# Broadcasts of two units moved ahead of PE's long blocks, and three gate products moved from VectorE to ScalarE and GpSimd

### Which function is being tuned?

```python
x_in, x_gate = split(einsum('bhwc,ec->bhwe', xp, in_proj_w))      # 96 -> 2 x 192
x_act = silu(conv2d_3x3(x_in))                                    # depthwise, as B*H*W tokens
# _mamba(x_act):
xm, z = split(einsum(u, in_w));  xm = silu(conv1d_3(xm) + b)
dt_r, Bm, Cm = einsum(xm, xp_w);  dt = softplus(dt_r @ dt_w + dt_b)
h = exp(dt * A) * h + (dt * x) * B        # per token, 192 channels x 16 states
y = (einsum(h, C) + xm * D) * silu(z)
ym = einsum(y, out_w)                     # 192 -> 192
# outside:
ym = ym * silu(x_gate)                    # the gate product
out = einsum(ym, out_proj_w)              # 192 -> 96
```

### Which lines change?

The two matmuls that broadcast units 9 and 13 are issued at the end of unit 8 and unit 12 of PE's program, ahead of the output projection (unit 8) and of the z and gate projections (unit 12); the first step-size product of unit 8 goes ahead of both. The three gate products of a run leave DVE: ACT copies the mixed rows from PSUM to an SBUF tile (`dx`, or `xh` in the drained run), and Pool multiplies that by the gate. PE's second mixing product waits for the ACT copy, the output projection for the last Pool product.

```diff
--- before.py
+++ after.py
@@ -290,7 +290,8 @@
         DX = Steps(sem("pool_dtx"), "x0 x1 rest0 x2 rest1 lo0 rest2 lo1 lo2")
         XC = Steps(sem("act_xc"), "hi0 hi1 mid0 hi2 mid1 mid2")
         PEQ = Steps(sem("pe_post"), "mo0 mo1 mo2 op0 op1")
-        DVQ = Steps(sem("dve_post"), "yg0 yg1 yg2")
+        MOC = Steps(sem("act_mo"), "mc0 mc1 mc2")
+        GQ = Steps(sem("pool_post"), "yg0 yg1 yg2")
         ACQ = Steps(sem("act_post"), "ot0 ot1")
 
         def filter_banks(run, par):
@@ -298,6 +299,10 @@
             if run == 1:
                 return ps_x[:, 1, 0, :], ps_x[:, 1, 1, :], ps_x[:, 0, 0, :]
             return bank_a, bank_b, ps_y[:, par, :]
+
+        def mixed(r, n):
+
+            return dx[:, n, :] if r < RUNS else xh[:, n, 0:TC]
 
         def all_runs(eng, body):
 
@@ -470,6 +475,17 @@
                             if k == 2:
                                 ins.then_inc(PE.sem, 1)
 
+                AHEAD_OF_BLOCK = (9, 13)
+
+                def broadcast(r, s):
+
+                    tile, m = s // 8, s % 8
+                    wait(pe, h_ready, r * UN + s - 1)
+                    for j in range(2):
+                        ins = mm(ps_x[:, s % 2, j, :], xsel[:, 2 * (m % 2) + j, :], dx_stack[:, tile, m // 2, :],
+                                 True, True)
+                    ins.then_inc(x_ready, 1)
+
                 def gate(out, par, tile):
                     win_ = xin[:, par, :, :].rearrange("c b (h w) -> c b h w", w=W + 2)
                     if tile < 2:
@@ -482,18 +498,15 @@
                     for s in range(UN):
                         U = r * UN + s
                         if S:
-                            tile, m = s // 8, s % 8
+                            tile = s // 8
                             if s % 8 == 0:
                                 pe.wait_ge(dx_in[tile], (r + 1) * NPART * 16)
                             if U < 2:
 
                                 wait_step(pe, AX, 1, ("raw2", "xa1")[U])
 
-                            wait(pe, h_ready, U - 1)
-                            for j in range(2):
-                                ins = mm(ps_x[:, s % 2, j, :], xsel[:, 2 * (m % 2) + j, :], dx_stack[:, tile, m // 2, :],
-                                         True, True)
-                            ins.then_inc(x_ready, 1)
+                            if s not in AHEAD_OF_BLOCK:
+                                broadcast(r, s)
                         if s % 2 == 1 and ((S and s >= 5) or (post and s < 5)):
 
                             late = s < 5
@@ -545,7 +558,7 @@
                             mm(bank_a[0:64], xpw[:, 0, :], xs[:, nx, 0, :], True, False)
                             mm(bank_a[64:128], xpw[:, 0, :], xs[:, nx, 1, :], True, False)
                         if post and s == 7:
-                            wait_step(pe, DVQ, q, "yg0")
+                            wait_step(pe, MOC, q, "mc0")
                             mm(bank_b[64:128], wmo[:, 256:320], zs[:, nx, 0, :], True, False)
                             mm(bank_b[0:64], wmo[:, 256:320], zs[:, nx, 1, :], True, False)
                         if pre and s == 7:
@@ -554,17 +567,19 @@
                         if post and s == 7:
                             mm(bank_b[64:128], wmo[0:64, 320:384], zs[0:64, nx, 2, :], False, True)
                             mm(bank_b[0:64], wmo[64:128, 320:384], zs[64:128, nx, 2, :], False, True).then_inc(PEQ.sem, 1)
+                        if pre and s == 8:
+                            wait_step(pe, AC, i1, "xp")
+                            mm(bank_a, dtw[:, 0, 0:128], xp[:, :], True, True).then_inc(PE.sem, 1)
+                        if S and s + 1 in AHEAD_OF_BLOCK:
+                            broadcast(r, s + 1)
                         if post and s == 8:
-                            wait_step(pe, DVQ, q, "yg2")
+                            wait_step(pe, GQ, q, "yg2")
                             outs = ps_y[0:C, nx, :], bank_b[0:C, :]
                             mm(outs[0], wout[:, 0, :], gs[:, nx, 0, :], True, False)
                             mm(outs[1], wout[:, 0, :], gs[:, nx, 1, :], True, False)
                             mm(outs[0], wout[64:128, 1, :], gs[64:128, nx, 2, :], False, True).then_inc(PEQ.sem, 1)
                             mm(outs[1], wout[0:64, 1, :], gs[0:64, nx, 2, :], False, True).then_inc(PEQ.sem, 1)
                         if pre:
-                            if s == 8:
-                                wait_step(pe, AC, i1, "xp")
-                                mm(bank_a, dtw[:, 0, 0:128], xp[:, :], True, True).then_inc(PE.sem, 1)
                             if s == 9:
                                 if post:
                                     wait_step(pe, ACQ, q, "ot1")
@@ -695,6 +710,13 @@
                                 wait_step(act, PE, i1 - 1, "dt1")
                                 wait(act, bc_stored, 32 * i1)
                                 nc.scalar.activation(xp[:, :], bank_a, ACT.Copy).then_inc(AC.sem, 1)
+                        if post:
+
+                            for n in {6: (0, 1), 7: (2,)}.get(s, ()):
+                                wait_step(act, DX, min(r, RUNS - 1), f"lo{n}")
+                                wait_step(act, PEQ, q, f"mo{n}")
+                                nc.scalar.activation(mixed(r, n), (bank_b, ps_y[:, nx, :], bank_b)[n], ACT.Copy)\
+                                    .then_inc(MOC.sem, 1)
                         if post and s == 8:
 
                             for n in range(2):
@@ -788,13 +810,6 @@
                                 nc.vector.scalar_tensor_tensor(
                                     xs[:, pv, tile, :], xs[:, pv, tile, :], cols[:, tile, 4:5],
                                     ps_y[:, (3 * pv + tile) % 2, :], ALU.mult, ALU.add).then_inc(y_out, 1)
-                        if post:
-
-                            for n in {6: (0, 1), 7: (2,)}.get(s, ()):
-                                wait_step(dve, PEQ, q, f"mo{n}")
-                                nc.vector.tensor_tensor(gs[:, nx, n, :], (bank_b, ps_y[:, nx, :], bank_b)[n], gs[:, nx, n, :],
-                                                        ALU.mult).then_inc(DVQ.sem, 1)
-
                 all_runs(dve, body)
 
             @block.gpsimd
@@ -802,10 +817,17 @@
                 def tt(out, a, b, op):
                     return nc.gpsimd.tensor_tensor(out, a, b, op)
 
+                def gated(r, q, nx, n):
+
+                    wait_step(pool, MOC, q, f"mc{n}")
+                    tt(gs[:, nx, n, :], mixed(r, n), gs[:, nx, n, :], ALU.mult).then_inc(GQ.sem, 1)
+
                 def body(r, par, t, k, conv, pre, S, post):
                     i1, q, nx = r + 1, r - 1, 1 - par
                     for s in range(UN):
                         U = r * UN + s
+                        if post and s in (6, 7):
+                            gated(r, q, nx, (0, 2)[s - 6])
                         if S:
                             if s == 0:
                                 pool.wait_ge(bc_in, r * 32 + 32)
@@ -817,6 +839,8 @@
                                c_t[:, par, b:b + 1, :].to_broadcast([128, 2, TC]), ALU.mult).then_inc(p_ready, 1)
 
 
+                        if post and s == 6:
+                            gated(r, q, nx, 1)
                         for tile, at, mine in ((0, 11, S), (1, 2, post), (2, 3, post)):
                             if s == at and mine:
                                 rr, pv = (r, par) if tile < 1 else (r - 1, 1 - par)
```

### What did one profiled run look like?

How to read it: one execution, slowest core, us unless ns; L and a number is a source line. 1 busy time by engine, 2 the same in 40 slices (tenths; PEclk the granted TensorE clock), 3 DMA queues, 4 the chain that set the end, 5 groups by cost and what they waited for, 6 DMA issues and landing times. The chain is left out here.

```text
span 1225.8 us, 12882 instructions; the slowest of 8 cores (1214.1 to 1225.8 us)
## 1 busy us (share of the span) xinstructions
PE 962.2 (78%) x3722; PEld 350.8 (29%) x3722; DVE 937.0 (76%) x1296; ACT 695.2 (57%) x1371; POOL 654.0 (53%) x370
## 2 busy tenths in 40 slices
PE   0789798898898899889889884655466859969993
PEld 0223122222122222222222220110155635545541
DVE  4001999989989989989999989999264647725885
ACT  0255775685685675775775765443043535536774
POOL 5012687677677768768778768766332023300222
PEclk9999899999999999989999986585678979979996
DMA  8016888779878879878969759984056795275011
GB/s 213 0 57 147 189 202 218 162 183 212 183 185 199 193 175 194 190 176 200 194 177 203 193 149 214 209 189 125 21 132 223 171 183 128 103 160 98 1 52 52
DMA packets 81990, 191.66 MB, mean 156 GB/s; under 512 B 10496, under 2 KB 42368, under 8 KB 80608
## 3 DMA queue, kind: packets, MB, share of 16 engines
q1 hardware_dynamic: 79120, 176.07, 63.1%
q10 hardware_dynamic: 2800, 14.77, 3.4%
HBM read 155.15 MB, written 35.65 MB: 156 GB/s over the span
## 5 line engine op out<-in xcount | busy, mean ns | idle before, releaser
L803 POOL TENSOR_TENSOR p<-h,c_t 128x1024 f32<-128x1024 f32 x192 | 452.3, 2356 | 202.5 <-DVE h L778 191.6
L778 DVE TENSOR_TENSOR_SCAN h<-da,hst,ps_x 128x512 f32<-128x512 f32 x384 | 468.6, 1261 | 0.0
L770 DVE TENSOR_TENSOR ps_x<-ps_x,b_t 128x512 f32<-128x512 f32 x384 | 245.4, 684 | 118.6 <-PE ps_x L418 118.5
L628 ACT ACTIVATE da<-dtb,a_neg 128x512 f32<-128x512 f32 x384 | 254.3, 712 | 142.7 <-DVE h L778 105.1
L418 PE MATMUL ps_x<-dx_stack,xsel 128*128 128x512 bf16 x384 | 126.6, 415 | 85.8 <-DVE h L778 84.9
L418 PE MATMUL ps_y<-p,ysel 128*32 128x512 f32 x768 | 117.6, 689 | 4.9 <-POOL p L803 4.9
L418 PE MATMUL ps_pp<-early_x 128*128 128x512 f32 x252 | 119.4, 605 | 0.0
L418 PEld LDWEIGHTS ps_x<-dx_stack,xsel 128*128 128x128 bf16 x384 | 26.1, 99 | 240.2 <-DVE h L778 152.5
L1305 POOL TENSOR_TENSOR early_x<-early_x,mix_coef 128x384 f32<-128x384 f32 x33 | 33.0, 1000 | 106.9 <-DVE early_x L1281 106.9
L1403 POOL TENSOR_TENSOR b_out<-b_t,b_o 96x512 f32<-96x512 f32 x16 | 20.9, 1308 | 111.5 <-DVE b_o L1544 103.6
L418 PE MATMUL ps_y<-early_x 128*64 128x512 f32 x252 | 62.2, 625 | 12.3 <-ACT early_x L736 12.3
(11 more groups left out here) (184 smaller groups left out, 1564.1 us busy)
## 6 DMA issues: line engine op xcount, KB each, us to landing
dtb<-dt_rows SPq DMA_DIRECT2D x192, 512.0 KB, 8.2
dx_rows<-dx_parts SPq DMA_DIRECT2D x24, 384.0 KB, 5.4
dx_stack<-dx_rows SPq DMA_DIRECT2D x72, 128.0 KB, 4.5
dt_rows<-dt SPq DMA_DIRECT2D x96, 64.0 KB, 5.8
b_at<-spectrum SPq DMA_DIRECT2D x6, 768.0 KB, 19.5
b_dd<-spectrum_back SPq DMA_DIRECT2D x12, 384.0 KB, 12.2
dft_fwd<-in_dft ACTq DMA_DIRECT2D x1, 4224.0 KB, 21.1
b_t<-bc_rows SPq DMA_DIRECT2D x8, 512.0 KB, 7.1
```

The source lines that it names most:

```text
L628: ins = nc.scalar.activation(da[:, sv % NDA, j, :], dtb[:, sv % NDT, j, :], ACT.Exp, scale=a_neg[:, 2 * sv + j:2 * sv + j + 1])
L770: nc.vector.tensor_tensor(bu[:, j, :], bu[:, j, :], b_t[:, par, b, :], ALU.mult)\
L778: ins = nc.vector.tensor_tensor_scan(h[:, s % NH, j, :], decay[:, j, :], bu[:, j, :], hst[:, 2 * s + j:2 * s + j + 1], ALU.mult, ALU.add)
L803: return nc.gpsimd.tensor_tensor(out, a, b, op)
```

### How long did it take before?

| | |
|---|---|
| median of 3 runs (lowest, highest) | 1279.39 us (1231.89, 1303.56) |
| profiled execution: its own time | 1227.61 us |
| its span, slowest core | 1225.8 us (8 cores: 1214.1 to 1225.8) |
| busy share of the span | PE 78%, DVE 76%, ACT 57%, Pool 53% |
| busy in 331 to 424 us (one steady run, 93 us) | PE 82.03, DVE 89.47, ACT 64.73, Pool 70.86 us; granted clock 0.98 |
| a 96x512 ACT copy out of PSUM (`ot<-ps_y`) | 593 ns |

### What was predicted before the run?

VectorE was taken to set the pace, except where broadcasts come late. Gains of 2.5 us a run (18 to 28 us), against 1.3 us lost in the drained run, net some 20 us: 1279 to 1258 us, range 1203 to 1280.

### Faster or slower?

Faster: a run takes 1.6% less time than it did.

| | before | changed |
|---|---|---|
| median (lowest, highest) | 1257.06 us (1231.89, 1303.56) | 1213.12 us (1212.45, 1213.74) |
| ratio to before | | 0.9836 [0.9813, 0.986] |
| profiled execution, slowest core's span | 1225.8 us | 1211.9 us |
| end of the first layer (start of the last `ot` copy), mean of 8 cores | 883.0 us | 860.7 us |
| from there to the end of the span, mean of 8 cores | 336.8 us | 345.5 us |

A forecast was written before the change was run, and what follows sets the result against it.

The forecast's parts named there:

- What bounds the kernel: From the second run of 512 columns on, VectorE sets the pace, busy 87 to 90 of each 93 us, except where broadcasts come late.
- The waits before units 9 and 13 go, and new ones come behind them: VectorE's 1.01 and 1.94 us waits go; unit 10 then waits, coming 1.7 us earlier; about 0.8 us stays at unit 13.
- The sum for a steady run, 2.5 us or more: Gain at units 10 and 13 together: 2.5 us a run, up to 4 if TensorE finds slack later; 18 to 28 us in all.
- The two terms: Per steady run: unit 10 some 1.7 us earlier, and about 0.8 us kept of the 1.94 us wait at unit 13.
- The ceiling of 4.9 us a run: Most that VectorE could lose per run: 2.0 us gate products plus waits of 1.0 and 1.9; 34 us over seven runs.
- The three gate products on VectorE, 2.0 us a run: They cost VectorE about 0.66 us each; moving them off counted as 2.0 us of the most that could go per run.
- Pool holds the output projection: Copy plus 1.27 us Pool product replaces VectorE's 0.66 us; last product, and output projection, no more than some tenths earlier.
- The drained last run, 1.3 us longer: In the last run, the copy plus Pool product lengthen the bare chain by about 1.3 us.
- The way to the slower side: Late Pool products push output projection, softplus and next stack by 2 to 3 us a run; about 1290 us; chance of slower 0.07.

The follow-up runs named there:

- run 6: Not a follow-up: one kernel's pass over 512 columns, the one lacking the convolution; on the slowest core 94.4 us before, 89.0 us in the changed kernel.

### Why was the prediction right on the time and wrong on where it came from?

The forecast ratio was 1258/1279, 0.984, with 20 us less; the measured one is 0.9836 [0.9813, 0.986]. The time of 1213 us lies in the stated range of 1203 to 1280, near its lower end, since the forecast started from a median of 1279 us and the ratio is taken from times of 1232 and 1235 us. That the 20 us were met is in part luck: about half of the gain came through TensorE's clock, which the forecast did not have, and the gate products, on which it counted, gave little.

**What bounds the kernel: right.** VectorE sets the pace and loses time where the broadcast comes late.

**The waits before units 9 and 13 go, and new ones come behind them: right in kind.** In the steady run that was read, unit 10 was forecast 1.7 us earlier and came 1.6 us earlier, counted from the start of the run (37.4 against 39.0 us). At unit 13 all of the wait of 1.94 us went and 0.82 came back before unit 14, so 1.1 us stayed, where 0.8 was forecast.

**The sum for a steady run, 2.5 us or more: too high for the run it was taken from.** That run went from 92.7 to 90.9 us, 1.8 us less. The two terms were right in size (1.6 and 1.1 us against 1.7 and 0.8). The step that failed is that nothing would be lost behind them: a wait of 0.67 us came up before unit 11, whose broadcast stands behind a PE block that waits for ScalarE's step sizes, and the one before unit 16 grew by 0.14 us.

**The ceiling of 4.9 us a run: too low, because it was read from a run that lacks half of what was lost.** In the kernel before, four of the six runs 1 to 6 on the slowest core were 2.5 us longer than in their short form (three took 95.2 us where that one took 92.7; the last, without a convolution behind it, 94.4 where it is 91.9 on another core), with waits of 2.6 us before unit 9 and 2.8 before unit 13. They went from 95.2 to 90.9 us in the best case, 4.3 us less, and the last of them from 94.4 to 89.0, 5.4 us less and past the ceiling. TensorE's granted clock fell in them, to a mean of 0.57 over the 4 us behind its wait of 2.1 us for the gate product. With three matmuls without use put into that wait and nothing else changed, the kernel took 0.9925 [0.9907, 0.9943] of its time, the granted clock behind the filled wait was 1.00 in the run that was read, and the long wait before unit 9 was left in 1 of 48 runs of the eight cores, against 31 of 48: the idle wait, through the clock, cost that much. With this, the Trainium skill's page "TensorE: Matmul & The Clock Gate", section "What's actually happening", agrees with the runs: it says that activity is what releases the throttle, and that the gate is set by how busy TensorE has been of late.

**The three gate products on VectorE, 2.0 us a run, as part of the gain: the main miss.** With them moved and TensorE's order left as it was, the kernel took 0.9972 [0.9958, 0.9986], and a short run 92.3 us instead of 92.7. With the order changed and the gate products left on VectorE it took 0.9837 [0.9808, 0.9866], the same as the whole change. The main cause of the measured gain is therefore TensorE's new order, that of unit 9 above all: with broadcast 9 and the step-size product moved and broadcast 13 not, the ratio was 0.9867 [0.985, 0.9885]. The 0.4 us a run that the gate products bring are mostly given back in the drained run (1.9 us longer on the mean of the cores), so that the first layer ends at 860.7 us with them moved and at 861.3 without (means of the 8 cores). The new order does two things. It takes the broadcast out from behind the output projection, worth 92.7 to 91.3 us in a steady run (with broadcast 13). And it puts 1.7 us of matmuls into TensorE's wait for the gate product, so that the clock no longer falls there, worth 2.5 us in each of four runs. From the first unit to the last, on the slowest cores, the kernel before and the one with only TensorE's order changed differ by 20.7 us. Of these I count 9.9 us for the clock (four runs of 2.5), 9.8 us for the order in runs 1 to 6 (five times 92.72 less 91.26, and 2.5 in run 6, which has no convolution behind it: 91.9 on a core where it is short, against 89.4) and 0.8 us in run 0.

**Pool holds the output projection: right, and its price is shown.** The last product was forecast no more than some tenths earlier; the output projection starts 30.5 us into the run, against 30.9 before. VectorE's 2.0 us bring 0.4 us in a steady run once the order is changed (91.3 to 90.9), since the copy and the Pool product make the output projection, and with it unit 10, wait. With the Pool products, and so the gate itself, left out a steady run took 90.1 us and the whole kernel 0.9771 [0.9754, 0.9788]. The copy is there because Pool does not read the mixed rows where PE leaves them: the Trainium skill's page "GPSIMD Engine Reference", section "Key points", says that it cannot access PSUM. No run here tried it.

**The drained last run, 1.3 us longer: right for the route, and the clock came on top.** From the start of the last unit to that of the last `ot` copy it is 23.1 to 23.2 us on all cores before, and 24.4 to 24.5 with only the gate products moved. In the changed kernel it is 24.3 or 24.4 us on three cores and 24.9 to 25.5 on the other five. On its slowest core, from the last product of `xs` on VectorE to the first `ot` copy it is 14.6 us before (867.38 to 881.99) and 16.8 us after (846.15 to 862.99), 2.2 us more. Timeline before, then after:

```profile
878.22 0.69 DVE L795 TENSOR_TENSOR gs<-ps_pp,gs 128x512 f32<-128x512 f32 x1 [1.59 <-PE ps_pp L418]
...
878.97 1.10 PE L418 MATMUL ps_y<-gs,wout 128*96 128x512 f32 x2 [0.80 <-DVE gs L795]
...
881.99 0.59 ACT L704 ACTIVATE ot<-ps_y 96x512 f32<-96x512 f32 x1 [27.89 <-PE ps_pp L418]
```

```profile
857.29 1.26 POOL L818 TENSOR_TENSOR gs<-xh,gs 128x512 f32<-128x512 f32 x1 [0.52 <-ACT xh L718]
...
858.61 1.10 PE L423 MATMUL ps_y<-gs,wout 128*96 128x512 f32 x2 [2.10 <-POOL gs L818]
...
862.99 0.59 ACT L726 ACTIVATE ot<-ps_y 96x512 f32<-96x512 f32 x1 [5.78 <-PE ps_pp L423]
```

Up to the start of the output projection it is 0.9 us more (12.5 against 11.6 us), with a wait of 2.10 us for the gate product instead of 0.80. The rest is the output projection itself: from its start to the first copy 3.0 us before and 4.4 us after, at a mean granted clock of 1.00 before (878.9 to 882 us) and 0.66 after (858.6 to 863 us).

**The way to the slower side**, that Pool's products would push everything behind them by 2 to 3 us a run, did not come: with only the gate products moved the kernel was not slower either.

**What stays open:** why the clock fell in some runs of a kernel and not in others with the same idle times. In the drained run of the changed kernel TensorE waits 2.10 us ahead of the output projection on all eight cores, and the projection's matmuls are slow on five of them and at full speed on three. The changed kernel has such runs too (92.2 and 94.1 us); in the first of them the fall is at the run's start, mean clock 0.61 from 388.6 to 393 us, behind a wait of 2.27 us. With TensorE's order changed and the gate products on VectorE, the runs from 1 to 5 were of one length but for one on one core. Open too is why the second layer, with the same code, took 8.7 us longer in the changed kernel's profile.

### What carries over to other kernels?

Ahead of an in-order engine's wait, issue the work that another engine needs next and that is ready: it takes this work out from behind the block, and on TensorE it can keep the clock, which here was worth as much again. Where one run of a loop is read for a prediction, look at the lengths of all the runs first; a loop with two lengths hides a cause that the short one does not show. Taking work from the busiest engine buys little while it meets the same late input further on (here 0.4 us a run of some 2.0), and a route over two engines can make that input later still.

### What did the runs show of the hardware that was not expected?

Three added 128x512 matmuls per run, with no use, made the kernel 0.75% faster: VectorE's waits over 2.2 us in the steady runs fell from 8 to 2 on most cores. Behind a TensorE wait of 2.1 us that follows one of 1.0 us, the granted clock fell in some runs and not in others, and where it fell the output projection and what follows it up to the broadcast took 1.6 us longer (5.5 against 3.9 us); behind the wait at unit 12 a fall of the clock cost 0.9 us. With five broadcasts issued ahead, VectorE's waits on TensorE moved to Pool (1.35 us) and ScalarE (0.56 us) with the sum almost unchanged.
